# Attention mask added to the scores by a TensorE product in place of two GpSimd selections a head

**Profiler page.** How to read it: one execution, slowest core, us unless ns; L and a number is a source line. 1 busy time by engine, 2 the same in 40 slices (tenths; PEclk the granted TensorE clock), 3 DMA queues, 4 the chain that set the end, 5 groups by cost and what they waited for, 6 DMA issues and landing times.

```text
span 941.3 us, 23514 instructions
## 1 busy us (share of the span) xinstructions
PE 793.2 (84%) x6290; PEld 590.8 (63%) x6290; DVE 783.5 (83%) x2516; ACT 589.6 (63%) x1349; POOL 551.1 (59%) x1345
## 2 busy tenths in 40 slices
PE   1799999889999989999999898999999789996470
PEld 0466766666666666666666666666667367765470
DVE  7778899899989888898999898989886688884681
ACT  1477777777777777777777677777776324341351
POOL 5266666666666566666666666666567137776424
PEclk9999999999999999999999999999999799999595
DMA  9000000000000000000000000000000281111210
GB/s 262 10 1 1 2 1 1 0 0 0 0 0 0 0 0 0 0 0 0 0 0 0 0 0 0 0 0 0 0 1 2 58 257 45 34 45 30 55 52 21
DMA packets 27521, 20.71 MB, mean 22 GB/s; under 512 B 4384, under 2 KB 22560, under 8 KB 27488
## 3 DMA queue, kind: packets, MB, share of 16 engines
q1 hardware_dynamic: 24368, 18.97, 7.0%
q0 software_dynamic: 3120, 1.35, 0.7%
HBM read 11.24 MB, written 9.08 MB: 22 GB/s over the span
## 4 chain that ended last, share of the span: by engine, by line
PE 42%; DVE 18%; issue 16%; ACT 13%; POOL 8%; DMA 1%; DVEq 0%; POOLq 0%; ACTq 0%
PE ps_o L1164 6%; PE ps_a L1140 6%; ACT k_diag L943 6%; PE ps_a L1141 5%; PE ps_w L1105 5%; POOL slot_tok L866 5%; PE ps_w L1098 5%; ACT probs L959 4%; DVE xn L512 4%; PE ps_s L1151 4%; PE ps_s L1152 3%; DVE neg_max L435 3%; PE ps_o L1169 3%; DVE at L512 2%; PE ps_b L1181 2%
## 5 line engine op out<-in xcount | busy, mean ns | idle before, releaser
L818 POOL TENSOR_SCALAR_AFFINE_SELECT probs<-probs 128x256 f32<-128x256 f32 x512 | 213.2, 416 | 258.2 <-ACT probs L959 255.0
L435 DVE TENSOR_REDUCE neg_max<-ps_a 128x2 f32<-128x512 f32 (+1 forms) x384 | 260.7, 686 | 50.1 <-PE ps_a L1141 44.0
L959 ACT ACTIVATE probs<-ps_s 128x384 f32<-128x384 f32 x512 | 245.1, 494 | 69.9 <-PE ps_s L1152 63.9
L1141 PE MATMUL ps_a<-k_diag,qT_max 128*128 128x512 f32 x384 | 224.9, 586 | 0.0
L1151 PE MATMUL ps_s<-qT,k_diag 128*128 128x256 f32 x512 | 181.4, 354 | 6.3 <-ACT probs L959 6.2
L1140 PE MATMUL ps_a<-mask_sb,eye_b 128*128 128x512 bf16 x384 | 150.3, 391 | 8.8 <-ACT qT_max L951 5.2
L821 POOL TENSOR_SCALAR_AFFINE_SELECT probs<-probs 128x128 f32<-128x128 f32 x512 | 149.2, 291 | 0.0
L1152 PE MATMUL ps_s<-qT,k_diag 128*128 128x256 f32 x512 | 143.3, 280 | 0.0
L1151 PEld LDWEIGHTS ps_s<-qT,k_diag 128*128 128x128 f32 x512 | 97.4, 190 | 36.2 <-ACT probs L959 20.6
L1105 PE MATMUL ps_w<-eye_r,aug 128*128 128x128 f32 x768 | 93.0, 252 | 19.7 <-ACT k_diag L943 8.1
L1152 PEld LDWEIGHTS ps_s<-qT,k_diag 128*128 128x128 f32 x512 | 97.3, 190 | 17.3
(11 more groups left out here) (156 smaller groups left out, 1480.3 us busy)
## 6 DMA issues: line engine op xcount, KB each, us to landing
x_dram<-x_sb SPq DMA_DIRECT2D x1, 4096.0 KB, 16.8
out_x<-fin SPq DMA_DIRECT2D x16, 256.0 KB
w_sb<-in_w SPq DMA_DIRECT2D x8, 256.0 KB, 4.2
slot_tok<-lot_tok,lot_slot POOLq DMA_INDIRECT x64
mask_f<-in_masks SPq DMA_DIRECT2D x1, 512.0 KB, 3.7
ow_sb<-in_ow SPq DMA_DIRECT2D x2, 256.0 KB, 4.4
b_sb<-in_b SPq DMA_DIRECT2D x1, 512.0 KB, 4.2
x_sb<-in_x SPq DMA_DIRECT2D x1, 384.0 KB, 3.3
```

What stands on the lines that cost most here:

```text
L435: v.tensor_reduce(o, i, AX.X, ALU.max, negate=True).then_inc(max_done, 1)
L818: gp.affine_select(out=d, in_=d, compare_op=ALU.is_ge, fill=zero, base=0, pattern=[[0, 2], [1, P]], channel_multiplier=-1)
L959: s.activation(probs[j % NPB][:], ps_s[j % 2][:, P:4 * P], ACT.Exp, scale=SM_SCALE).then_inc(exp_done, 1)
L1141: mm(bank, q, keys, start=False, stop=True).then_inc(sa_done, 1)
```

**Old kernel.**

| what | before |
|---|---|
| measured time | 944.39 us |
| profiled execution, its own time | 942.99 us |
| span of its profile | 941.3 us |
| TensorE busy (matmul) | 793.2 us, 84% |
| VectorE busy | 783.5 us, 83% |
| ScalarE busy | 589.6 us, 63% |
| GpSimd busy | 551.1 us, 59% |
| of it, the two selections | 213.2 + 149.2 us, 512 each |
| exponential, 128x384 | 245.1 us, 494 ns each |
| chain that ended last | PE 42%, DVE 18%, issue 16%, ACT 13%, POOL 8% |

**Task.**

```python
scores = jnp.einsum('bhqd,bhkd->bhqk', q, k) * sm_scale
i = jnp.arange(T)[:, None]
j = jnp.arange(T)[None, :]
mask = (j > i) | (j < i - (WINDOW - 1))
scores = jnp.where(mask[None, None], jnp.float32(-jnp.inf), scores)
attn = jax.nn.softmax(scores, axis=-1)
out = jnp.einsum('bhqk,bhkd->bhqd', attn, v)
...
x = x + _layernorm(attn_block(_layernorm(x)))
x = x + _layernorm(ffn_block(_layernorm(x)))
```

**Modification.** A third row of masks is loaded and cast to bf16: zeros for the first 128 columns, then three 128x128 masks with 0 where a query may see a key and -1e30 elsewhere. For each head TensorE first writes the mask into columns P to 4P of the bank (identity times mask), and the two score products accumulate onto it; the first of them is cut to the 128 query columns that are used. `causal`, with its two selections, and its semaphore are gone, and the value products wait for the exponential instead. Everything else is as it was.

```diff
-        mask_f = sb("mask_f", [P, 2, 4 * P])
-        mask_sb = sb("mask_sb", [P, 2, 4 * P], BF16)
+        mask_f = sb("mask_f", [P, 3, 4 * P])
+        mask_sb = sb("mask_sb", [P, 3, 4 * P], BF16)
...
-            def causal(b, j):
-
-
-                J = NH * b + j
-                pool.wait_ge(exp_done, J + 1)
-                settle(pool, pool_passed)
-                pr = probs[j % NPB]
-                d = pr[:, 0:2 * P].rearrange("p (a q) -> p a q", a=2)
-                gp.affine_select(out=d, in_=d, compare_op=ALU.is_ge, fill=zero, base=0,
-                                 pattern=[[0, 2], [1, P]], channel_multiplier=-1)
-                e = pr[:, 2 * P:3 * P]
-                gp.affine_select(out=e, in_=e, compare_op=ALU.is_ge, fill=zero, base=-1,
-                                 pattern=[[-1, P]], channel_multiplier=1).then_inc(sel_done, 1)
-
...
                 for j in range(NH):
-                    if has(n):
-                        causal(n, j)
                     if f2 and j == 3:
...
                 bank = ps_s[j % 2]
-                mm(bank[:, 0:T], k_diag[par][:, g, c, P:T], qT[par][:, g, :])
-                mm(bank[:, T:2 * T], k_diag[par][:, g, c, 0:P], qT[par][:, g, :])\
+                mm(bank[:, P:4 * P], eye_b[:], mask_sb[:, 2, P:4 * P], start=True, stop=False)
+                mm(bank[:, P:T], k_diag[par][:, g, c, P:T], qT[par][:, g, P:T], start=False, stop=False)
+                mm(bank[:, T:2 * T], k_diag[par][:, g, c, 0:P], qT[par][:, g, :], start=False, stop=True)\
                     .then_inc(s_done, 1)
...
-                pe.wait_ge(sel_done, NH * b + HG * g + HG)
+                pe.wait_ge(exp_done, NH * b + HG * g + HG)
...
+    keys = np.concatenate([np.zeros((P, P)), causal.T, causal.T, np.where(q > k, 0.0, NEG)], 1)
+    masks = np.stack([np.tile(causal, (1, HG)), np.tile(window, (1, 2)), keys], 1).astype(np.float32)
```

More of the change, by code:

```diff
@@ L286, in layer_kernel @@
         exp_done = sem("exp_done")
-        sel_done = sem("sel_done")
         pv_done = sem("pv_done")
@@ L1397, in shape_tables @@
     window = np.concatenate([np.where(k > q, 0.0, NEG), causal], 1)
-    masks = np.stack([np.tile(causal, (1, HG)), np.tile(window, (1, 2))], 1).astype(np.float32)
+    keys = np.concatenate([np.zeros((P, P)), causal.T, causal.T, np.where(q > k, 0.0, NEG)], 1)
+    masks = np.stack([np.tile(causal, (1, HG)), np.tile(window, (1, 2)), keys], 1).astype(np.float32)
     return {"cos": tile(np.cos(ang)), "sin": tile(sin), "masks": masks,
```

**Predicted.** The prediction saw no single engine as the bound in the attention loop (TensorE 84% busy, VectorE 83%). It summed 944 + 45 (TensorE's added columns) - 15 (rotary sum) + 1 (mask load) = 975 us, range 945 to 1022.

**After the run.** The edit cost 1.4% of the run time.

The changed kernel took 957.67 us (median of four runs, 956.61 to 958.70) against 944.19 for the kernel before in the same comparison: ratio 1.0145, 95% interval 1.0128 to 1.0163. It is 13.5 us slower. The forecast was 975 us, 31 us slower, so the direction was right and the size of the move was more than twice too large.

The account below looks back on a forecast made before the run.

Parts of the forecast that it names:

- The price of the mask product: TensorE, each head: 384 bf16 columns take 0.17 us on the chain; counted as +0.16 us a head, 82 us over 512 heads.
- halving the first score product: TensorE, each head: cutting the first score product from 256 to 128 columns may give back nothing.
- The slower rate for a narrow product: TensorE: a 128-column float32r product might take 0.21 us instead of 0.1, adding 31 us, to about 1006 us.
- The share on the path: Attention loop: about 55% of TensorE's added 82 us falls where TensorE is on the chain, +45 us.
- The longer mask load and its cast: Loading and casting the longer mask adds about 1 us.
- what goes away lies off the path: GpSimd's selections, 213.2 and 149.2 us busy, are off the path: value products waited for them once, 0.4 us in 550.
- the rotary sum moving forward: GpSimd reaches the sum earlier, freeing up to 0.96 us an image; half taken for a possible new collision, 15 us back.
- The prediction's own fast case: TensorE's added columns fall into its waits and VectorE shortens each image by half a microsecond: 929 us; faster had chance 0.12.
- The collision that the prediction named: GpSimd's 1.30 us rotary sum runs beside a 16-column VectorE operation, which takes 1.15 us instead of about 0.19.

**Why the prediction had the direction right and the size wrong.**

**The cause.** The change is two large opposite effects. With neither selections nor mask product (the final scores are then not masked), the kernel took 909.5 us, 36.3 us less than the kernel before it. The mask product then lifts it to 957.7, by 48 to 50 us (20.80 to 22.33 us an image, 1.53 x 32 = 49). The sum is +13.5 us. The slowdown comes from TensorE's longer program: it is busy for 492.3 of 500 us inside the loop, where it was busy for 451.9, and its share of the chain that ended last rose from 42 to 70%.

**The price of the mask product was right.** The prediction took 0.17 us for 384 bf16 columns and nothing back from halving the first score product, 0.16 us a head. The chain of the changed kernel shows 0.18 us for the mask, 0.06 for the halved product and 0.17 for the next, 0.41 where two products took 0.24: 0.17 us a head. With the first product back at 256 columns and the mask at 512, the two score products took 0.12 + 0.12, the same as 0.06 + 0.17, and the kernel 23.1 us more, near the 0.05 us a head, some 26 us over 512 heads, that the mask's 128 added columns take on the chain. So what the narrow product saves, the one behind it loses. That the loading of new weights sets this floor is likely, but not shown. The Trainium skill, "TensorE: Matmul & The Clock Gate", section "LDWEIGHTS (loading the stationary operand)", puts a weight load at its columns divided by 1.2, in ns, which is an estimate of 107 ns for 128 columns. The trace agrees for the bf16 weights of the mask product (0.10 us a load), but records 0.19 us for a load of float32r weights; two of those are longer than the 0.24 us that the two products took together, so such loads overlap in the records.

**The slower rate for a narrow product did not come.** The prediction allowed 31 us for it. The 128-column product took 0.06 us on the chain, against 0.12 for 256 columns.

**The share on the path was roughly right, but it is no constant.** The prediction put 55% of TensorE's 82 us on the path, 45 us. With the mask product added and the selections kept, the kernel took 34.1 us more; with the selections gone, the same addition cost about 49. The price depends on what else holds the image up: with both, an image took 23.09 us, and TensorE still waited for VectorE for 11.7 of 500 us, a wait that is absent in the changed kernel. The longer mask load and its cast, put at 1 us, moved the first exponential by 0.2 us (45.2 to 45.4).

**The step that failed is the size of the gain.** The prediction said that what goes away lies off the path, and gave 15 us for the rotary sum moving forward. The measured gain is 36.3 us alone, and 34.1 - 13.5 = 20.6 us with the mask product in place. How the miss of 17.5 us is shared out depends on which of the two is put in first. With the selections dropped first, the gain is 21 us above the forecast and the mask product some 4 us above its own. With the mask product first, the gain is 6 us above the forecast, and the mask product, 34.1 us for a forecast 45, is the larger part. On the average of the two orders the gain is 28 us for a forecast 15 and the mask product 42 for a forecast 45, so it is the gain that was mis-sized. The prediction's own fast case, VectorE shortening each image by half a microsecond, was too small as well: without the mask product each image was shorter by 1.22 us.

**Where the gain comes from.** The collision that the prediction named is real: GpSimd's 1.3 us rotary sum ran beside a 16-column VectorE subtraction of 0.19 us and held it for 1.15. The prediction halved these 0.96 us because the sum would meet another small operation. It does: that one, `ln_b`, takes 0.41 to 0.67 us where it took 0.15. What was missed is the rest of the stretch of VectorE's program from there to `at`, the operation for which TensorE waited 1.40 us an image before it could transpose the second norm's output. That wait stood in the trace of before (33.7 us from 100 to 650 us) and was not used. Without the mask product, the image is shorter by just what this stretch is shorter (read in one image of each kernel; the next image of each gives the same within 0.02 us):

| kernel | `ln_b` start to `at` start, us | of it, to the end of the subtraction | an image, us | time against before, us |
|---|---|---|---|---|
| before | 5.88 | 2.26 | 22.02 | 0 |
| no selections, GpSimd's waits kept | 5.51 | 1.92 | 21.63 | -11.6 |
| all selections, rotary sum ahead of head 7's | 5.06 | 1.67 | 21.20 | -22.9 |
| no selections, no waits | 4.66 | 1.56 | 20.80 | -36.3 |

Over 32 images the shorter stretch comes to 12, 26 and 39 us, near what the kernels gained. The first part of the stretch holds the sum's collision: it gave back 0.70 us an image in the last kernel. The other 0.52 us came behind the subtraction, where GpSimd's two later `aug` subtractions (0.73 us each) and its selections run beside VectorE's norm operations: those on `at` and `xn` took 0.73 and 1.30 us before and 1.04 and 0.59 in the last kernel, and the addition to `x_sb` 0.52 and then 0.41. The prediction had no term for this second group. With the selections dropped but their waits kept, 0.34 of the 0.37 us is the sum's: no longer behind head 7's selections, it starts 0.53 us ahead of the 16-column cast and holds that for 0.62 us.

**What the sum missed besides.** The two terms of the forecast, the mask product's price and the selections' gain, were added as if independent. Adding the values measured alone, 34.1 - 36.3, would have forecast no change at all. Once TensorE is 98.5% busy, GpSimd's place is worth almost nothing: with the old waits put back into the changed kernel, the stretch from `ln_b` to `at` grew from 4.75 to 5.25 us, the image from 22.33 to 22.34, and the kernel took 960.4 us, 1.2 us more than the changed kernel when each is taken over its own kernel before, within the intervals. With the selections themselves back as well, the stretch took 6.05 us and the image 23.09: there VectorE held TensorE up again.

**What to carry to other kernels.**

Before moving work onto an engine that is 90% busy in the stage, take its added stream in full and ask how much of its waiting the same change removes; a gain that frees another engine ends where the loaded one is full. When work is dropped from an idle-looking engine, look at what stands behind it in that engine's program and what that runs beside: here, without the mask product, GpSimd's waits for the exponentials cost 24.6 us and the 362 us of selections behind them 11.6; beside the mask product the same two cost 1.2 and 19.4 (34.1 - 14.7). A long GpSimd operation on two SBUF operands beside a tiny VectorE one is worth a move of one line: 22.9 us here. And read the list of what the loaded engine waits for before pricing a gain: the 1.40 us an image that TensorE waited for VectorE's `at` were the sign that VectorE's program held the image up.

**What the runs showed of the hardware that was not expected.**

- A VectorE operation of 16 columns ran until the GpSimd operation beside it ended. In the kernel before, the subtraction started at 403.49 us and ended at 404.64, the rotary sum at 404.59. In kernels where the sum starts at another place, `ln_b` (2 columns) and a cast of 16 columns within SBUF were held in the same way (0.64 and 0.80 us instead of 0.15 and 0.17). The Trainium skill, "SBUF — State Buffer", section "SBUF: two separate sides", says that the port pair shared by VectorE and GpSimd is an exclusive lock held for the whole instruction, and the loser fully blocks; the trace agrees, as the ends lie within 0.05 us of each other. Row maxima from PSUM ran beside the sum at their usual 0.69 us.
- A float32r product of 128 columns with new weights saved nothing over one of 256 in this dense stream: 0.06 + 0.17 against 0.12 + 0.12 us for it and the one behind.
- A kernel with TensorE at 90% in the loop had 2.5% to give by moving one GpSimd operation one place ahead, without any change of work (943.73 to 920.87 us).
